# Keeping the turned tiles in the place of X, storing them in the second stage, and moving the destination checks to VectorE

### Which function is being tuned?

```python
x = x + gnn(_layernorm(x), node_vec1, src, dst, edge_attr_4, edge_attr_8, ...)
x = x + ffn(_layernorm(x), ...)

# gnn, per node and per edge
h0 = x0 @ W_lin1_0 * z * inv_m             # x0, x1: the columns of node_input
h1 = einsum('nuc,uv->nvc', x1, W_lin1_1) * z * inv_m
hid = silu(edge_length_embedded @ fc_w0 / sqrt(NB))
w = hid @ fc_w1 / sqrt(RN)                 # wA, wB, wC, wD
xs0, xs1 = h0[edge_src], h1[edge_src]      # the gather
mid0 = concat([wA * xs0 * sh0, wD * einsum('euc,ec->eu', xs1, sh1) * INV_SQRT3])
mid1 = concat([wB * xs0 * sh1, wC * xs1 * sh0])
y = segment_sum(mid, edge_dst) * inv_nb    # the scatter
out = c_s * (x @ W_sc * z * inv_m) + c_x * (y @ W_lin2 * z * inv_2m)
# ffn, per expert e
out = out + combine[:, e] * (gelu(tokens @ w1[e] + b1[e]) @ w2[e] + b2[e])
```

### What does the change do?

The turned pairs are copied back over the tiles of `X_all` that they came from, and no longer into `xnT_p`; they are stored to `xnT_d` from there by six transfers that ScalarE issues at the start of stage two. The tests of the destinations run on VectorE ahead of its first statistics, in fewer instructions and on integers; `rank` and `ncol` are made on VectorE after its last normalization, and their inputs are loaded later. The experts' matrices take the place of `X_all` in stage two: the first ones are loaded and split in groups 3 to 6 in place of 0 to 3, through `X[1]` and `part[7]` in place of `yT`, after the six stores have landed, and the second ones are loaded in group 5. Two small fills at the start of stage two move into the branch that isn't taken here.

```diff
+W_FROM = 3
...
-            xnT_p = [s1(f"xnT_p{u}", [P, CT, D]) for u in range(4)]
...
                     for p in range(PAIRS):
                         u, n = p % 4, pair_tiles(p)
-                        sp.wait_ge(xnT_ready, p + 1)
-                        sp.dma_start(xnT_d[p, :, 0:n, :], xnT_p[u][:, 0:n, :]).then_inc(xnT_out[u], 16)
...
                         sp.wait_ge(h_ready, p + 1)
                         sp.dma_start(h_table...[:, CT * p:CT * p + n, :], hrow[u][:, 0:n, :]).then_inc(h_out[u], 16)
+                        if p == PAIRS // 3:
+                            sp.dma_start(dst_i[:, :], dst[:, 0:NG * GT]).then_inc(base_in, 16)
...
                     for u in range(4):
                         sp.wait_ge(h_out[u], 16 * len(range(u, PAIRS, 4)))
-                        sp.wait_ge(xnT_out[u], 16 * (len(range(u, PAIRS, 4)) + (u == (PAIRS - 1) % 4)))
...
-                    pool.wait_ge(dst_in, 16 * 2)
-                    pool.tensor_copy(base_f[:, :, :], base_i[:, :, :])
-                    chain.then(pool.tensor_copy(dst_f[:, :], dst_a[:, :]))
-                    chain.then(pool.tensor_tensor(diff[:, :], dst_f[:, 1:GROUP + 1], dst_f[:, 0:GROUP], ALU.subtract))
-                    chain.then(pool.tensor_scalar(diff[:, :], diff[:, :], 0.0, None, ALU.is_lt))
...
-                    pool.wait_ge(x_in[len(LOADS) - 1], 16)
-                    pool.dma_start(w2_s[:, :, :, :], w2).then_inc(moe_w_in, 16)
...
                         act.wait_ge(tr_ready, p + 1)
-                        since(act, lin_ready, p - 3)
-                        since(act, xnT_out[u], 16 * (p // 4))
-                        act.copy(xnT_p[u][:, 0:n, :], tps[p % 2][:, 0:n, :]).then_inc(xnT_ready, 1)
+                        act.copy(X_all[:, CT * p:CT * p + n, :], tps[p % 2][:, 0:n, :]).then_inc(xnT_ready, 1)
...
+                    dve.wait_ge(check_const, 1)
+                    dve.wait_ge(dst_in, 16 * 2)
+                    dve.tensor_copy(base_f[:, :, :], base_i[:, :, :])
+                    chain.then(dve.scalar_tensor_tensor(diff[:, :], dst_a[:, 1:GROUP + 1], 1.0, dst_a[:, 0:GROUP], ALU.mult, ALU.is_lt,
+                                                        accum_out=bad[0:NG, 0:1]))
...
                     stats(0)
...
+                    dve.wait_ge(base_in, 16 * 6)
+                    dve.tensor_tensor(rank..., dst_i..., base_b[:, :, None, :].to_broadcast((P, NG, QS, SUBS)), ALU.subtract)
+                    dve.wait_ge(off_ready, 1)
+                    dve.tensor_tensor(ncol[:, :], ncol_i[:, :], off[:, :], ALU.add)
...
+            def w_upper(e):
+                return part[7][:, :].rearrange("p (b n) -> p b n", b=2) if e % 2 else X[1][:, :, :]
+
+            def store_xnT(act):
+                turned = xnT_d.rearrange("c p t d -> p c t d")
+                kept = X_all[:, 0:CT * LASTC, :].rearrange("p (c t) d -> p c t d", t=CT)
+                for a in range(0, LASTC, 6):
+                    act.dma_start(turned[:, a:a + 6, :, :], kept[:, a:a + 6, :, :]).then_inc(xnT_out, 16)
+                for t in range(CT):
+                    act.dma_start(turned[:, LASTC, t, :], X_all[:, CT * LASTC, :]).then_inc(xnT_out, 16)
...
-                            if isinstance(g, int) and g < NE // 2:
-                                stage_w1(sp, 2 * g)
-                                stage_w1(sp, 2 * g + 1)
+                            if isinstance(g, int) and g == W_FROM:
+                                sp.wait_ge(xnT_out, 16 * XNT_STORES)
+                            if isinstance(g, int) and 0 <= g - W_FROM < NE // 2:
+                                stage_w1(sp, 2 * (g - W_FROM))
+                                stage_w1(sp, 2 * (g - W_FROM) + 1)
+                            if isinstance(g, int) and g == W_FROM + 2:
+                                sp.dma_start(w2_s[:, :, :, :], w2).then_inc(moe_w_in, 16)
...
                         silu(0, 0)
+                        store_xnT(act)
                         by_groups(act, step)
```

More of the change, by code:

```diff
@@ L116, in gnn_moe @@
         router_s = sb("router_s", [P, 2, NE])
-        w1_hi = sb("w1_hi", [P, NE, 2, D], F32R)
-        w1_lo = sb("w1_lo", [P, NE, 2, D], F32R)
-        w2_s = sb("w2_s", [P, NE, 2, D])
         b1_s = sb("b1_s", [P, NE, 2])
@@ L138, in gnn_moe @@
         moe_w_in = semw("moe_w_in")
+        xnT_out = semw("xnT_out")
+        XNT_STORES = 6
         zrow_in = semw("zrow_in")
@@ L152, in load_e8 @@
                 sp.dma_start(e8_s[v][32 * h:32 * h + 2 * NB, :], e8[bass.ds(g, 1), h, :, :].rearrange("g f e -> (g f) e")).then_inc(e8_in[v], 16)
-        with ExitStack() as c1:
+        with ExitStack() as cx, ExitStack() as c1:
+            X_all = sb("X_all", [P, NT, D], ctx=cx)
             def s1(name, shape, dt=F32):
@@ L163, in gnn_moe @@
             PAIRS = NC
-            X_all = s1("X_all", [P, NT, D])
             st = s1("st", [P, NT, 6])
@@ L174, in gnn_moe @@
             dst_i = s1("dst_i", [P, NG * GT], I32)
-            dst_f = s1("dst_f", [NG, GROUP + 1])
             diff = s1("diff", [NG, GROUP])
-            base_bf = s1("base_bf", [P, NG, SUBS])
             base_i = s1("base_i", [NG, 2, SUBS], I32)
@@ L191, in gnn_moe @@
             w_in, wl_in, z_in, dst_in, base_in = sem("w_in"), sem("wl_in"), sem("z_in"), sem("dst_in"), sem("base_in")
-            pool_const, pool_step, check_step = sem("pool_const"), sem("pool_step"), sem("check_step")
+            pool_const, pool_step, check_const = sem("pool_const"), sem("pool_step"), sem("check_const")
             dve_step, bn_done, var_ready, std_ready = sem("dve_step"), sem("bn_done"), sem("var_ready"), sem("std_ready")
+            off_ready = sem("off_ready")
             const_ready, w_scaled = sem("const_ready"), sem("w_scaled")
@@ L197, in gnn_moe @@
             h_out = [sem(f"h_out{u}") for u in range(4)]
-            xnT_out = [sem(f"xnT_out{u}") for u in range(4)]
             bad_ready, bad_ps = sem("bad_ready"), sem("bad_ps")
@@ L211, in _ @@
                     sp.dma_start(base_i[:, :, :], firsts).then_inc(dst_in, 16)
[L212 to L217, removed]
                     for p in range(PAIRS):
                         u, n = p % 4, pair_tiles(p)
-                        sp.wait_ge(xnT_ready, p + 1)
-                        sp.dma_start(xnT_d[p, :, 0:n, :], xnT_p[u][:, 0:n, :]).then_inc(xnT_out[u], 16)
-                        if n < CT:
-                            sp.dma_start(xnT_d[p, :, n:CT, :], xnT_p[u][:, 0:CT - n, :]).then_inc(xnT_out[u], 16)
                         sp.wait_ge(h_ready, p + 1)
                         sp.dma_start(h_table.rearrange("(t p) d -> p t d", p=P)[:, CT * p:CT * p + n, :], hrow[u][:, 0:n, :]).then_inc(h_out[u], 16)
+                        if p == PAIRS // 3:
+                            sp.dma_start(dst_i[:, :], dst[:, 0:NG * GT]).then_inc(base_in, 16)
+                            sp.dma_start(base_b[:, :, :].rearrange("p g j -> p (g j)"),
+                                         bases.rearrange("j g -> (j g)")[None, 0:NG * SUBS].to_broadcast((P, NG * SUBS))).then_inc(base_in, 16)
+                            for j in range(SUBS):
+                                sp.dma_start(ncol_i[j * RANKS:(j + 1) * RANKS, :],
+                                             bases[SUBS + j:SUBS + j + 1, :].to_broadcast((RANKS, NG))).then_inc(base_in, 16)
                         if p == PAIRS // 2:
@@ L246, in _ @@
                     pool.sem_inc(pool_const, 1)
+                    chain.then(pool.iota(nodes[:, :], [[1, 1]], base=0, channel_multiplier=STEP_NODES, allow_small_or_imprecise_dtypes=True))
+                    pool.memset(bad[:, :], 0.0).then_inc(check_const, 1)
                     for c, (a, b) in enumerate(LOADS):
@@ L252, in _ @@
                     chain.then(pool.iota(eighth[:, :], [[-1, NE]], base=NE, channel_multiplier=0, allow_small_or_imprecise_dtypes=True))
-                    chain.then(pool.iota(nodes[:, :], [[1, 1]], base=0, channel_multiplier=STEP_NODES, allow_small_or_imprecise_dtypes=True))
                     for j in range(SUBS):
@@ L256, in _ @@
                                              allow_small_or_imprecise_dtypes=True))
-                    chain.then(pool.memset(bad[:, :], 0.0))
-                    pool.wait_ge(dst_in, 16 * 2)
-                    pool.tensor_copy(base_f[:, :, :], base_i[:, :, :])
-                    chain.then(pool.tensor_copy(dst_f[:, :], dst_a[:, :]))
-                    chain.then(pool.tensor_tensor(diff[:, :], dst_f[:, 1:GROUP + 1], dst_f[:, 0:GROUP], ALU.subtract))
-                    chain.then(pool.tensor_scalar(diff[:, :], diff[:, :], 0.0, None, ALU.is_lt))
@@ L264, in _ @@
[L264 to L286, removed]
-                    pool.wait_ge(x_in[len(LOADS) - 1], 16)
-                    pool.dma_start(w2_s[:, :, :, :], w2).then_inc(moe_w_in, 16)
+                    pool.sem_inc(off_ready, 1)
@@ L314, in _ @@
                     for p in range(PAIRS):
```

(56 more changed lines are left out.)

### What does the profiler show before the change?

One profiled execution on the slowest core, in us unless ns is written; L12 is line 12 of the kernel. 1 busy time (PEld: TensorE's weight loads), 2 busy tenths in 40 slices (PEclk: granted clock), 3 DMA queues, 4 the chain that ended last, 5 costly groups with the idle time before them and its releaser, 6 DMA issues.

```text
span 2202.1 us, 57166 instructions
## 1 busy us (share of the span) xinstructions
PE 2042.2 (93%) x22533; PEld 1518.0 (69%) x22533; DVE 1698.9 (77%) x3233; ACT 741.9 (34%) x1078; POOL 1580.6 (72%) x1623
## 2 busy tenths in 40 slices
PE   3767899999999999999999999999999999999998
PEld 3545577777677677677676677677777677677687
DVE  7467777877877877877877878877877887877763
ACT  2411233433433333433433333333333433433332
POOL 6277777777777777777777777777777777777720
PEclk9788799999999999999999999999999999999999
DMA  8743334434434434434434434434434434434410
GB/s 272 231 133 112 117 110 127 121 110 126 121 110 126 124 111 126 125 108 127 122 109 128 122 110 125 124 110 127 123 109 125 125 110 124 123 110 126 118 49 9
DMA packets 124725, 267.91 MB, mean 122 GB/s; under 512 B 36039, under 2 KB 62063, under 8 KB 124239
## 3 DMA queue, kind: packets, MB, share of 16 engines
q0 software_dynamic: 76912, 213.62, 33.5%
q1 hardware_dynamic: 46288, 50.15, 7.3%
q10 hardware_dynamic: 1264, 0.53, 0.1%
HBM read 244.77 MB, written 19.40 MB: 120 GB/s over the span
## 4 chain that ended last, share of the span: by engine, by line
PE 39%; POOL 31%; issue 13%; DVE 9%; ACT 2%; DMA 0%; POOLq 0%; DVEq 0%; ACTq 0%
POOL xs L769 31%; PE w_ps L935 7%; PE e_ps L564 7%; PE y_ps L657 5%; PE y_ps L655 4%; PE pair L489 4%; PE pair L532 3%; DVE mid L649 2%; PE pair L533 2%; PE pair L534 2%; DVE mid L648 2%; PE pair L925 2%; PE pair L501 1%; PE pair L497 1%; ACT L794 1%
## 5 line engine op out<-in xcount | busy, mean ns | idle before, releaser
L769 POOL DMA_INDIRECT xs<-h_table,src_s x1564 | 1543.5, 987 | 477.6 <-issue 467.6
L647 DVE TENSOR_TENSOR mid<-w_ps,xs 128x512 f32<-128x512 f32 x392 | 269.5, 687 | 328.3 <-PE w_ps L935 213.6
L935 PE MATMUL w_ps<-fc_s,hid 64*128 64x256 f32 x3136 | 459.1, 413 | 1.1 <-ACT hid L794 1.1
L564 PE MATMUL e_ps<-w_s,g_s 128*128 128x256 f32 x1568 | 395.7, 395 | 1.1 <-DVE X_last L638 0.7
L648 DVE TENSOR_TENSOR mid<-w_ps,xs 128x768 f32<-128x768 f32 x392 | 370.9, 946 | 0.0
L649 DVE TENSOR_TENSOR mid<-w_ps,xs 128x768 f32<-128x768 f32 x392 | 370.9, 946 | 0.0
L564 PEld LDWEIGHTS e_ps<-w_s,g_s 128*128 128x128 f32 x1568 | 286.1, 193 | 119.3 <-issue 86.6
L935 PEld LDWEIGHTS w_ps<-fc_s,hid 64*128 64x128 f32 x3136 | 277.9, 191 | 121.2 <-issue 87.2
L657 PE MATMUL y_ps<-mid,sel 128*32 128x128 f32 x9408 | 338.0, 278 | 0.0
L655 PE MATMUL y_ps<-mid,sel 128*32 128x256 f32 x3136 | 256.0, 399 | 82.8 <-DVE mid L649 73.4
L657 PEld LDWEIGHTS y_ps<-mid,sel 128*32 128x32 f32 x9408 | 280.4, 112 | 71.2 <-issue 5.6
(11 more groups left out here) (128 smaller groups left out, 1745.9 us busy)
## 6 DMA issues: line engine op xcount, KB each, us to landing
xs<-h_table,src_s POOLq DMA_INDIRECT x1564
xnT<-xnT_d SPq DMA_DIRECT2D x25, 256.0 KB
e_s<-in_e SPq DMA_DIRECT2D x196, 32.0 KB
xnT_d<-xnT_p SPq DMA_DIRECT2D x24, 256.0 KB, 3.0
h_table<-hrow SPq DMA_DIRECT2D x24, 256.0 KB, 2.8
X<-in_x SPq DMA_DIRECT2D x24, 256.0 KB
out<-X SPq DMA_DIRECT2D x24, 256.0 KB, 2.4
X_all<-in_x POOLq DMA_DIRECT2D x6, 896.0 KB, 15.6
```

Of the source, the lines that this page charges most:

```text
L564: last = pe.matmul(e_ps[:, t, :], g_s[e % 2][:, m, t * P:(t + 1) * P], w2_s[:, e, m, :], start=(m == 0), stop=(m == 1))
L647: dve.tensor_tensor(mk[:, :, 0:8:7, :], wk[:, :, 0:2, :], x_rows[:, :, None, 0:MUL].to_broadcast((P, n, 2, MUL)), ALU.mult)
L769: pool.indirect_dma_start(xs[v][:, q, pos, :], None, h_table, bass.IndirectOffsetOnAxis(ap=src_s[half][:, r * GT + q * SUBS + pos:r * GT + ...
L935: last = pe.matmul(w_ps[q % 2][:, par, h, :], hid[v][at, h, q * P:(q + 1) * P], fc1_s[at, :], start=True, stop=True)
```

### How fast was the old version?

| what | before |
|---|---|
| median of 3 runs | 2202.77 us |
| profiled execution, its time and its span | 2203.81 us, 2202.1 us |
| TensorE matmul busy | 2042.2 us (93%) |
| VectorE busy | 1698.9 us (77%) |
| GpSimd busy | 1580.6 us (72%), 1543.5 of them in the 1564 gathers |
| ScalarE busy | 741.9 us (34%) |
| first gather begins | 89.36 us |
| moved by DMA | 267.91 MB, mean 122 GB/s |

### What did the forecast say?

Stage one was taken as bound by transfers, then VectorE; stage two by GpSimd's gathers, later TensorE. First gather 23 to 24 us earlier, less 0 to 3 us for moved stores, gave 2180 us, likely 2173 to 2188.

### What happened to the run time?

The kernel now needs 1.4% less time.

The changed kernel takes 2172.94 us, the median of 4 runs (2167.94 to 2175.11), against 2202.69 us (2201.21 to 2205.88) for the kernel before. The ratio is 0.986, with a 95% interval of 0.984 to 0.988: faster by 29.8 us.

What follows compares the result with a forecast made beforehand.

Steps and rivals of the forecast that it cites:

- head start: End of stage one: first gather near 66 us instead of 89.36, 23 to 24 us earlier, moving the end by as much.
- the 16 us of the sum: Stage one, VectorE: checks, an estimated 5 us, start near 11 us; tiles 33.5 and some 8 us follow, ending near 58.
- stage one bound by transfers: Stage one: DMA 0.92 busy at 313 GB/s; removing 6.4 MB of stores and 2 MB of matrices takes away 27 us.
- 0 to 3 us: Stage two: delayed stores need some 30 us of spare DMA; slower landings should cost GpSimd little, 0 to 3 us.
- the feared way to about 2208 us: Stage two: stores block gathers 21 us, groups 3 to 6 await late matrices, gain eaten; slower given chance 0.02.
- later TensorE does: Stage two: GpSimd's gathers set the pace at first, later TensorE, 159.86 busy of 164 us.
- The sum: Whole kernel: GpSimd's and TensorE's pace both begin with the first gather; 23 to 24 us earlier moves the end equally.
- the term for stage two: Stage two: the moved stores' slower landings cost GpSimd 0 to 3 us; splitting matrices only moves to groups where VectorE idles.

### Why was the prediction right in its direction and too small in its gain?

**The main cause is the earlier first gather.** GpSimd's gathers start at 65.24 us where they started at 89.36, and from there they run back to back to the last one: 1564 of them, 1.291 us from start to start in both kernels. The chain of gathers lasts 2017.4 us against 2018.2 before, so the 24.1 us of the start arrive at the end. When the start was held back by 16.4 us with the changed second stage, the time rose by 16.6 us.

**The head start was sized right: 23 to 24 us forecast, 24.1 measured** (22.9 to 23.7 between timed runs of stage one alone). VectorE was to end near 58 us and did at 57.2; the checks on it were put at 5 us and took 3.6, from 6.8 to 10.4 us. Here two errors cancelled, which was luck: the checks ended some 5.6 us before the 16 us of the sum, and VectorE then waited 4.7 us for TensorE to free the buffers of normalized tiles and took 2 us for `rank` and `ncol`, neither of which the sum had.

**Its split was not quite as told.** The argument opened with stage one bound by transfers, 27 us of which the change takes away. With the stores alone put back the first gather moves by 9.5 us; with the checks alone put back on GpSimd by 12.6; with both by 18.8, and the last 5.4 us come with the other pieces, the 2 MB of second matrices and the waits for four buffers, which no run tried apart. So the checks were the largest single part: they slowed three normalizations from 1.06 to 9.36 us, and two more pieces of work by 3 us each, at the head of the chain that ends stage one when the stores are out of the way. Neither part alone would have given the 24 us. Rows of the kernel before, two of GpSimd and one of VectorE:

```profile
14.55 3.59 POOL L262 TENSOR_TENSOR diff<-dst_f 98x2048 f32<-98x2048 f32 x1
18.24 5.39 POOL L263 TENSOR_SCALAR diff<-diff 98x2048 f32<-98x2048 f32 x1
...
14.88 3.27 DVE L389 TENSOR_TENSOR rz<-rz,zcol 128x3 f32<-128x3 f32 x1
```

The Trainium skill, "SBUF — State Buffer", section "SBUF: two separate sides", says that VectorE, in a mode that uses two ports, and GpSimd take the ports that they share by an exclusive lock for a whole instruction, and that the other is fully blocked. The rows agree: the three normalizations end at 23.78, 26.20 and 27.55 us, each 0.15 us after a GpSimd pass (23.63, 26.05 and 27.39). That the lock goes to whichever starts first, as the page has it, the rows don't show: by its record the first normalization began at 18.19 us, ahead of the pass at 18.24 with which it ends.

**Moving the stores beside the gathers cost nothing, as forecast at the low end of 0 to 3 us.** The first product came 11.2 us after the first gather (6.7 before), but GpSimd went on issuing as fast as before (63 gathers counted in an early stretch of 80 us, before 62) and never waited over 0.3 us for a buffer. So the feared way to about 2208 us, in which the stores block the gathers for 21 us, did not come about; the forecast gave no terms for the rest of those 28 us.

**Wrong: "later TensorE does" set the pace.** It was read from TensorE's 159.86 busy of 164 us. Busy was not bound: after 10.4 us of added TensorE work in group 12 the gathers went on without a wait and the delay was worked off by group 48, while 15.5 us taken from GpSimd in the same group raised the time by 15.5 us. (The time with the added TensorE work, 3.7 to 7.3 us higher with overlapping intervals, does not decide by itself.) The row that tells it stood in the page of before:

```profile
L769 POOL DMA_INDIRECT xs<-h_table,src_s x1564 | 1543.5, 987 | 477.6 <-issue 467.6
```

That is 1543.5 us busy in gathers and 467.6 us idle before them put down to issue, 1.29 us for each of 1564, and leaves next to no waiting. The sum survived, since it needed only that whoever sets the pace begins earlier.

**Wrong: the term for stage two.** It is the step that took the time out of the range. It was a loss of 0 to 3 us beside the head start; measured is a gain of 5.6 us (29.8 less 24.1; 2.3 to 11.1 by the interval). The head start alone gives 2178.6 us (2202.7 less 24.1), inside the forecast range; these 5.6 us put the time just below it. What these microseconds are stays open. Stage one doesn't hold them: timed alone it gains 22.9 to 23.7 us. The later splitting of the matrices doesn't: alone in the old kernel it gave 1.5 us (-1.1 to 4.4). The other runs with the changed second stage were also quicker than their start alone makes them, by the ratios: 6.6 us (2.0 to 11.0) with `rank` computed 13 times, 6.3 (0.4 to 12.0) with the stores back in stage one, 3.9 (0.3 to 7.6) with the checks back on GpSimd, 2.1 (-1.0 to 5.2) with both back. So a gain of a few microseconds is likely. A part may be chance: executions of one kernel lie up to 17 us apart (2176.0 to 2193.36 with the stores put back). In the two profiled executions, whose spans differ by 28.7 us, 4.6 us are left beside the start: 3.3 in the tail and 1.3 in the gathers. The short tail is not the change's own, since the execution with `rank` computed 13 times had one of 93.3 us, as before the change. The places of the tiles, the second matrices in group 5 and the two small fills weren't tried by themselves.

### What carries over to other kernels?

Before calling a busy engine the bound, look for the engine that is never held up: count times step against its whole stretch. Here 1564 gathers at 1.291 us fill stage two from end to end at GpSimd's 72%, while TensorE at 93% took 10 us more in one group and worked them off in the next 36. The margin between the two is small: a group of 16 gathers takes 20.7 us, and TensorE, busy 159.61 of 164 us, about 20.1 us of each, an estimate from these figures; gathers more than some 3% quicker would meet TensorE. A stage that only feeds such a chain is worth its full length, and its length is set by several things close together, so that the parts of a gain have to be taken together to show.

### What did the runs show of the hardware that was not expected?

TensorE falls out of its faster clock level in the middle of stage two when it runs dry. In the kernel before it waited 3.21 us for VectorE's products at about 1169 to 1172 us; two windows across that place (start and end in us; length; busy us and count of TensorE matmul, its weight load, VectorE, ScalarE and GpSimd; granted clock; DMA share; GB/s) show the granted clock at 0.80 and 0.94, means between its two levels of 2.4 and 1.2 GHz:

```profile
1160.00:1180.00 20.00, 16.79 (x152) 10.71 (x148) 14.35 (x37) 5.46 (x8) 15.12 (x17) 0.80 0.52 153
1180.00:1200.00 20.00, 20.00 (x215) 14.02 (x216) 16.23 (x28) 5.00 (x9) 15.12 (x17) 0.94 0.41 119
```

The same 24 matmuls that took 0.84 us before the wait took 1.51 us after it. Groups 51 and 52 together took 6.8 us longer than such groups do, and the gathers went on meanwhile. Such a spell is free in mid-stage, because the gathers wait for nobody, and costs at the end, where the tail holds what TensorE is behind. The kernel before had one in groups 95 and 96 and a tail of 93.1 us from the end of the last gather to the end of the span; the changed kernel had none there and a tail of 89.8 us. With `rank` computed 13 times over there was one in the same groups, and a tail of 93.3 us.

A gather that begins while VectorE makes a `sel` product is held up, and with it the chain that sets the pace. Three rows of the kernel before:

```profile
1169.04 0.69 DVE L1148 TENSOR_TENSOR sel<-eq,sh_s 128x512 f32<-128x512 f32 x1
1169.39 1.16 POOL L769 DMA_INDIRECT xs<-h_table,src_s  x1 [0.30 <-issue]
1170.85 0.94 POOL L769 DMA_INDIRECT xs<-h_table,src_s  x1 [0.30 <-issue]
```

All 148 gathers of that trace that began 0.05 to 0.45 us after the start of a `sel` product were long, and each ended 0.81 to 0.83 us after the end of the product; the changed kernel has 148 of them too. Of the 191 gathers over 1.05 us, 186 ran beside such a product. No run took the products away, so what that would give isn't measured.

The profiled executions of this study had tails of 88.6 to 93.3 us, and gather chains of 2011.8 to 2029.7 us from first to last start where nothing was added to GpSimd. The shortest chain had 184 gathers over 1.05 us and the longest 224. That is the scatter in which a change of 5 us is to be found.
